# Reordered first loads, attention ends and joint roots, with the causal mask added by VectorE in the search for the row maximum

## The diff under test

The loads of the first query weights go from ACT's queue to SP's, behind x and the identity. The mask is no longer a matmul: DVE adds it to the scores, in place in PSUM, in the instruction that finds the row maximum, four instructions for one. The sums of the rows and the centring of the weights of attention 1 move from unit 5 of attention 0 to its end, and the fold that needs no centring comes first. DVE takes the projected unit before it splits the first output weights; POOL adds the rotated halves of unit 1 before it splits the second key weights, and makes the first pairs after both; later pairs and skips are dealt out otherwise. In the last units PE does an output projection and the values of the unit before earlier. In attention 1 the roots and reciprocals of both sequences are taken together, and the convolution heads are dealt out otherwise over its fill places and those of experts 0.

```diff
@@ -438,12 +438,13 @@
             sp.dma_start(self.waves[:, i, :], dram[name]).then_inc(self.raw_loaded, 16)
         sp.dma_start(self.before[:, :], dram["before"]).then_inc(self.raw_loaded, 16)
 
-    def centre(self, dve):
-
+    def row_means(self, dve):
 
         dve.wait_ge(self.raw_loaded, 16 * self.RAW_LOADS)
         self.core.settle(dve, dve.tensor_reduce(self.row_sum[:, :, :], self.raw[:, 0:2, :, :], AX.X, ALU.add))
         self.core.settle(dve, dve.tensor_scalar(self.row_mean[:, :, :], self.row_sum[:, :, :], 1.0 / D, None, ALU.mult))
+    def centre(self, dve):
+
         for i in range(2):
             for c in range(DC):
                 row = self.raw[:, i, c, :]
@@ -467,11 +468,15 @@
 
     HEAD0 = FOLDS
 
+    def of_step(self, f):
+
+        return (2, 0, 1)[f // DC], f % DC
+
     def fold(self, pe, steps, banks):
         pe.wait_ge(self.raw_loaded, 16 * self.RAW_LOADS)
         for f in steps:
             wait_from(pe, self.kept, f - 1)
-            i, m = divmod(f, DC)
+            i, m = self.of_step(f)
             out = self.core.bank[banks[f % 2]]
             if i < 2:
...
@@ -590,6 +593,8 @@
 
         sp.dma_start(x[:, :, :], dram["x"].rearrange("b s d -> s b d")).then_inc(core.x_loaded, 16)
         sp.dma_start(ident[:, :], dram["ident"]).then_inc(core.ident_loaded, 16)
+        for c in range(DC):
+            sp.dma_start(w_raw[:, 0, c, 0:GQ], w_in[0, :, c, 0:GQ]).then_inc(first_q_loaded[c], 16)
         sp.dma_start(w_raw[:, 0, :, GQ:GC], w_in[0, :, :, GQ:GC]).then_inc(first_kv_loaded, 16)
         sp.dma_start(rope[:, :, :], dram["rope"].rearrange("s (a d) -> s a d", a=4)).then_inc(core.const_loaded, 16)
         sp.dma_start(mask[:, :], dram["mask"]).then_inc(core.const_loaded, 16)
...
@@ -646,12 +651,9 @@
         def scores(m):
             pe.wait_ge(qkT_done, m + 1)
             s = ps_s[m % 2]
-
-            pe.matmul(s[:, :], ident_r[:, :], mask_r[:, :, :].rearrange("p h k -> p (h k)"), start=True, stop=False,
-                      skip_group_check=True)
             for h in range(REP):
                 last = pe.matmul(s[:, h * S:(h + 1) * S], qkT[:, m % 2, h * HD:(h + 1) * HD],
-                                 qkT[:, m % 2, GQ:GQ + HD], start=False, stop=h == REP - 1, skip_group_check=True)
+                                 qkT[:, m % 2, GQ:GQ + HD], start=True, stop=True)
             last.then_inc(scores_done, 1)
 
         def turn_probs(m):
...
@@ -707,15 +708,16 @@
             else:
                 if m + 2 < M:
                     project(m + 2)
+                if m == M - 2:
+                    project_out(m - 2)
                 turn_qk(m + 1)
+            if m >= 1:
+                weigh_values(m - 1)
             if m == M - 2:
                 scores(m + 1)
-            if m >= 1:
-                weigh_values(m - 1)
             if 2 <= m < M - 2:
                 project_out(m - 2)
 
-        project_out(M - 4)
         turn_probs(M - 2)
         fill()
         turn_probs(M - 1)
...
@@ -730,10 +732,6 @@
             act.wait_ge(xt_done, b + 1)
             copy_hi(act, xT_h[:, b, :, :].rearrange("p c s -> p (c s)"), ps_s[b][:, 0:D]).then_inc(xt_hi, 1)
 
-        def load_first_q():
-            for c in range(DC):
-                act.dma_start(w_raw[:, 0, c, 0:GQ], w_in[0, :, c, 0:GQ]).then_inc(first_q_loaded[c], 16)
-
         def split_first_q(c):
             act.wait_ge(first_q_loaded[c], 16)
...
@@ -773,7 +771,7 @@
             wait_from(act, pt_done, m - 1)
             for h in range(REP):
                 last = act.activation(pr[:, m % 2, h, :], ps_s[m % 2][:, h * S:(h + 1) * S], ACT.Exp,
-                                      bias=nmax[:, m % 2, h:h + 1], accum_out=rsum[:, m % 2, h:h + 1])
+                                      scale=-1.0, bias=nmax[:, m % 2, h:h + 1], accum_out=rsum[:, m % 2, h:h + 1])
             last.then_inc(exp_done, 1)
 
         def probs_hi(m):
...
@@ -786,15 +784,11 @@
             wait_from(act, wo_done, turn_free(m))
             copy_hi(act, oT_h[turn(m)][:, :], ps_oT[:, :]).then_inc(ot_hi, 1)
 
-        load_first_q()
+        split_first_q(0)
         for b in range(B):
             x_hi(b)
-        for c in range(DC):
-            split_first_q(c)
+        split_first_q(1)
         split_first_kv()
-        act.wait_ge(core.const_loaded, 32)
-        copy_hi(act, ident_r[:, :], ident[:, :]).then_inc(mask_split, 1)
-        copy_hi(act, mask_r[:, :, :], mask[:, :].unsqueeze(1).to_broadcast([P, REP, S])).then_inc(mask_split, 1)
         copy_qk(0)
         split_q(1)
         split_kv(1)
...
         pool.memset(core.minus_half[:, :], -0.5).then_inc(core.half_set, 1)
         pool.wait_ge(core.half_set, 1)
         core.norm_gpsimd(pool, 0)
         split_kv(0)
+        add_rotated(1)
+        split_kv(1)
+        values_lo(0)
         ahead.pairs(pool, range(0, EARLY_PAIRS))
-        split_kv(1)
-        add_rotated(1)
-        values_lo(0)
         for m in range(M):
             normalise(m)
             if m + 2 < M:
...
@@ -930,8 +924,10 @@
 
         def row_max(m):
             dve.wait_ge(scores_done, m + 1)
-            dve.tensor_reduce(nmax[:, m % 2, :], ps_s[m % 2][:, :].rearrange("p (h k) -> p h k", h=REP), AX.X, ALU.max,
-                              negate=True).then_inc(max_done, 1)
+            for h in range(REP):
+                s = ps_s[m % 2][:, h * S:(h + 1) * S]
+                last = dve.tensor_tensor_reduce(s, s, mask[:, :], -1.0, LARGEST, ALU.add, ALU.min, nmax[:, m % 2, h:h + 1])
+            last.then_inc(max_done, 1)
 
         def recip(m):
             dve.wait_ge(exp_done, m + 1)
...
@@ -975,16 +971,12 @@
                 probs_lo(m - 1)
             if m in (1, 3):
                 split_q(m // 2 + 2)
-            if m == M - 2:
-                ahead.add_skip(dve, SKIPS_AT[m])
-            if m == M - 3:
-                ahead.centre(dve)
+            ahead.add_skip(dve, SKIPS_AT.get(m, ()))
             recip(m)
+            if m + 2 < M:
+                take_projected(m + 2)
             if m == 0:
                 split_out(0)
-            if m + 2 < M:
-                take_projected(m + 2)
-                ahead.add_skip(dve, SKIPS_AT.get(m, ()))
             if 1 <= m < M - 2:
                 output_lo(m - 1)
         row_max(M - 1)
@@ -992,8 +984,10 @@
         output_lo(M - 3)
         recip(M - 1)
         probs_lo(M - 2)
+        ahead.row_means(dve)
         probs_lo(M - 1)
         output_lo(M - 2)
+        ahead.centre(dve)
         output_lo(M - 1)
 
         def before_last_unit():
...
@@ -1319,6 +1313,7 @@
             fill(B + b)
         for unit in units[0:FIRST - 1]:
             hidden_sums(*unit)
+        fill(2 * B)
         if cfg.biased:
             pe.wait_ge(sig.cell_done, 1)
             for b in range(B):
...
             turned_hi(b)
-        keep()
+        for i in range(2 * B):
+            keep(i)
         act.wait_ge(sig.exp_in, L + 1)
         for b in range(B):
             last = act.activation(ex[:, b, :], logits[:, b, :], ACT.Exp, bias=nmax[:, b:b + 1], accum_out=total[:, b:b + 1])
         last.then_inc(sig.exp_done, 1)
         silu(*units[0])
+        keep(2 * B)
         if cfg.biased:
             act.wait_ge(sig.turned, 1)
             act.activation(cellT[:, :], ps_cells[:, 0:T], ACT.Copy).then_inc(sig.cellT_done, 1)
...
@@ -1613,9 +1610,8 @@
         act.activation(root[:, 0, 0:1], ident[:, 0:1], ACT.Sqrt)
 
     def scalar(act, fill):
-        def take_root(b):
-            act.wait_ge(norm2_done, b + 1)
-            act.activation(root[:, b, :], norm2[:, b, :], ACT.Sqrt).then_inc(root_done, 1)
+        def copy_q(b):
+            act.activation(qk[:, b, 0:D], ps_qk[b][:, 0:D], ACT.Copy).then_inc(q_copied, 1)
 
         for b in range(B):
             act.wait_ge(xt_done, b + 1)
@@ -1624,11 +1620,14 @@
         for b in range(B):
             act.wait_ge(qk_done, b + 1)
             act.activation(sq[:, b, :], ps_qk[b][:, :], ACT.Square).then_inc(sq_done, 1)
-            act.activation(qk[:, b, 0:D], ps_qk[b][:, 0:D], ACT.Copy).then_inc(q_copied, 1)
-        take_root(0)
+            if b == 0:
+                copy_q(b)
+        copy_q(1)
         fill(B, 0)
-        take_root(1)
-        fill(B, 1)
+        act.wait_ge(norm2_done, B)
+        act.activation(root[:, :, :], norm2[:, :, :], ACT.Sqrt).then_inc(root_done, 1)
+        for k in range(1, len(IN_ATTENTION1[B].heads)):
+            fill(B, k)
         ring.split_hi(act, Layer0.slots + 1)
         for b in range(B):
             fill(B + 1 + b)
...
 
             pool.wait_ge(q_copied, b + 1)
-            pool.wait_ge(inverted, b + 1)
+            pool.wait_ge(inverted, 1)
             q = by_frequency(qk[:, b, 0:D])
             pool.tensor_tensor(q, q, by_head(b, 0), ALU.mult).then_inc(q_scaled, 1)
         ring.split_lo_gpsimd(pool, Layer0.slots + 1)
 
     def vector(dve):
-        def invert(b):
-
-            y, a = rn[:, b, :], norm2[:, b, :]
```

(61 more changed lines are left out.)

## What the kernel has to compute

```python
x = x + _L0_attn_ref(_layernorm(x), Wq, Wk, Wv, Wo)        # 16 heads, 4 key/value groups, causal
x = x + _L0_xattn_ref(_layernorm(x), k, bias, ctx, ctx, 8) # long convolution
x = x + _L0_ffn_ref(_layernorm(x), ...)                    # 16 experts and a shared one
x = x + _L1_attn_ref(_layernorm(x), W_q, W_kv, W_o)        # Fourier values of unit length
x = x + _L1_xattn_ref(ctx, ctx, _layernorm(x), ssm_kernel, D, 8)
x = x + _L1_ffn_ref(_layernorm(x), Wr, Wg, Wu, Wd)         # 8 experts

# in _L0_attn_ref, after the rotation of q and k
scores = jnp.einsum('bhqd,bhkd->bhqk', q, k) / scale
scores = jnp.where(causal[None, None], scores, -jnp.inf)
attn = jax.nn.softmax(scores, axis=-1)

# in _L1_attn_ref
qf = jnp.fft.fft(q, axis=-1); kvf = jnp.fft.fft(kv, axis=-1)
qf = qf / jnp.sqrt(jnp.sum(jnp.abs(qf) ** 2, axis=-1, keepdims=True))
kvf = kvf / jnp.sqrt(jnp.sum(jnp.abs(kvf) ** 2, axis=-1, keepdims=True))
kvf = jnp.cumsum(kvf, axis=1)
values_hat = jnp.fft.ifft(qf * kvf, axis=-1).real
```

## Baseline

| what | value |
|---|---|
| median of 3 runs | 230.85 us (230.84 to 233.53) |
| the profiled execution, its own time | 231.91 us |
| its span on the slowest core, core 5 | 229.2 us |
| spans of the cores | 223.8 (core 6) to 229.2 us |
| mean granted TensorE clock | 0.984 on core 5, 0.999 on core 6, 0.977 on core 3 |
| busy: PE, DVE, POOL, ACT | 89%, 70%, 63%, 54% of the span |
| the chain that ended last, by engine | PE 63%, DVE 17%, issue 7%, POOL 5%, ACT 4%, DMA 3% |
| load of x, from issue to landing | 7.0 us |
| load of the first query weights, issued by ACT's queue | 2 loads of 256 KB, 6.4 us each |

### Profiler output for the unedited kernel

The page is one execution under the profiler, slowest core; times in us unless marked ns, Lnnn a source line. Parts: engine busy times, 40 slices in busy tenths (PEclk is TensorE's granted clock), DMA queues, the critical chain, the costliest instruction groups (busy, mean ns, idle before and its releaser), DMA issues.

```text
span 229.2 us, 4425 instructions; the slowest of 8 cores (223.8 to 229.2 us)
## 1 busy us (share of the span) xinstructions
PE 205.0 (89%) x1496; PEld 187.4 (82%) x1496; DVE 161.4 (70%) x364; ACT 124.7 (54%) x302; POOL 143.4 (63%) x158
## 2 busy tenths in 40 slices
PE   8398579999978899997999999998969899999993
PEld 6286468999867789896899999998747789999993
DVE  0477387679994659857699998996264876378843
ACT  2145728756568462153667667766545408676630
POOL 1143478777649689786687888777117526667731
PEclk9889979999999999999999999999999999999999
DMA  5951479970396081005245544654300401352001
GB/s 135 288 183 58 140 236 325 234 208 0 114 278 253 16 252 44 0 4 159 116 146 190 211 145 144 204 205 143 139 0 0 140 0 45 113 167 90 3 0 47
DMA packets 12261, 29.64 MB, mean 129 GB/s; under 512 B 2256, under 2 KB 5200, under 8 KB 11984
## 3 DMA queue, kind: packets, MB, share of 16 engines
q1 hardware_dynamic: 11952, 28.84, 39.0%
q10 hardware_dynamic: 288, 0.52, 1.0%
HBM read 29.10 MB, written 0.26 MB: 128 GB/s over the span
## 4 chain that ended last, share of the span: by engine, by line
PE 63%; DVE 17%; issue 7%; POOL 5%; ACT 4%; DMA 3%; POOLq 0%; ACTq 0%; DVEq 0%
PE bank L122 14%; PE bank L124 13%; PE bank L123 13%; DMA x<-in_x 3%; DVE c_oT L1098 3%; DVE taps_sb L457 2%; PE bank L1729 2%; PE bank L1576 2%; PE bank L626 1%; PE bank L629 1%; PE bank L267 1%; PE bank L627 1%; POOL a_w_l L138 1%; PE bank L380 1%; PE bank L382 1%
## 5 line engine op out<-in xcount | busy, mean ns | idle before, releaser
L138 POOL TENSOR_TENSOR f_h_l<-f_h,f_h_h 128x256 fp32r<-128x256 f32 x39 | 31.6, 812 | 24.7 <-ACT f_h_h L134 24.7
L122 PE MATMUL bank<-f_xT_h,in_h 128*128 128x256 f32 (+1 forms) x164 | 46.5, 284 | 0.0
L123 PE MATMUL bank<-f_xT_l,in_h 128*128 128x256 f32 (+1 forms) x164 | 46.2, 282 | 0.0
L124 PE MATMUL bank<-f_xT_h,in_l 128*128 128x256 f32 (+1 forms) x164 | 46.2, 282 | 0.0
L138 POOL TENSOR_TENSOR in_l<-in_raw,in_h 128x512 fp32r<-128x512 f32 x26 | 35.0, 1350 | 1.9 <-DVE xn L224 1.6
L123 PEld LDWEIGHTS bank<-f_xT_l,in_h 128*128 128x128 f32 (+1 forms) x164 | 30.9, 188 | 0.0
L122 PEld LDWEIGHTS bank<-f_xT_h,in_h 128*128 128x128 f32 (+1 forms) x164 | 30.9, 188 | 0.0
L124 PEld LDWEIGHTS bank<-f_xT_h,in_l 128*128 128x128 f32 (+1 forms) x164 | 30.8, 188 | 0.0
L134 ACT ACTIVATE in_h<-in_raw 128x1024 fp32r<-128x1024 f32 x21 | 22.2, 1057 | 14.0 <-PE bank L124 14.0
L122 PE MATMUL bank<-out_h,f_h_h 128*128 128x256 f32 (+1 forms) x82 | 25.2, 307 | 1.3 <-ACT f_h_h L134 0.9
L124 PE MATMUL bank<-out_h,f_h_l 128*128 128x256 f32 (+1 forms) x82 | 23.0, 281 | 0.0
(11 more groups left out here) (219 smaller groups left out, 595.8 us busy)
## 6 DMA issues: line engine op xcount, KB each, us to landing
in_raw<-in_L_in SPq DMA_DIRECT2D x21, 512.0 KB, 3.5
out_raw<-in_L_out SPq DMA_DIRECT2D x21, 256.0 KB, 3.8
taps_sb<-in_taps SPq DMA_DIRECT2D x2, 2048.0 KB, 12.0
a_w_raw<-in_L_attn_in SPq DMA_DIRECT2D x3, 768.0 KB, 4.3
a_wo_raw<-in_L_attn_out SPq DMA_DIRECT2D x4, 512.0 KB, 4.8
picked<-in_pick SPq DMA_DIRECT2D x1, 704.0 KB, 12.2
a_w_raw<-in_L_attn_in ACTq DMA_DIRECT2D x2, 256.0 KB, 6.4
x<-in_x SPq DMA_DIRECT2D x1, 256.0 KB, 7.0
```

Of the source, the lines that this page charges most:

```text
L122: pe.matmul(out, lh, rh, start=start, stop=False, **more)
L123: pe.matmul(out, lh, rl, start=False, stop=False, **more)
L124: return pe.matmul(out, ll, rh, start=False, stop=stop, **more)
L138: return eng.tensor_tensor(dst, src, hi.bitcast(F32), ALU.subtract)
```

## A guess before measuring

The prediction took single chains, not the sum of PE's work, to set the pace. Its terms, 2.5 + 2.0 + 0.9 - 1.2 + 0.8 + 0.5 + 1.6 + 0.4 = 7.5 us, took 230.85 to 223.3 us, range 219.5 to 227.8 us.

## Timing with the edit

Faster: a run takes 2.9% less time than it did.

The changed kernel took 224.98 us, the kernel before 231.0 us (medians of 4 runs each); the ratio is 0.971, with a 95% interval of 0.963 to 0.979. The profiled execution took 225.09 us, with a span of 223.2 us on its slowest core, core 4. In some executions, whatever the kernel, some cores of a die ran the last part of the program at a lower clock; the ratios leave out the runs that this disturbed most, and spans are compared between cores that it did not touch.

The account below looks back on a forecast made before the run.

Parts of the forecast that it names:

- The load of x: Start of the kernel: x no longer shares the DMA engines with the query weights, a gain of 0.5 us.
- The wait in units 0 and 1: First units: rotation ahead of the output weights, POOL's addition for unit 1 ahead of its split, gain about 2.5 us.
- The centring moved out of unit 5: Attention 0: row sums (1.21 us) and centring (1.14 us) move into DVE's idle time at its end, gain 2.0 us.
- Later pairs and the earlier output projection: End of attention 0: these two changes together give about 0.8 us.
- The mask: Attention 0: PE drops 0.23 us in four PE-bound units, gain 0.9 us; DVE's longer search loses 1.2 us.
- Attention 1: Joint roots, and no filling heads after the second sum matmul instead of two, bring the turn forward by 1.6 us.
- One head fewer ahead of experts 0: Ahead of experts 0: one head fewer there gives 0.4 us.
- The strongest opposing way: Attention 0: masked search takes 2 us per unit, DVE paces all eight units, 10.4 us more, ending at 233.7 us.

## Looking back

### Why the prediction was right, and where it was not

The time, 224.98 us, came within the range and near the middle forecast, 223.3 us, and the direction was right. The way there was not the one described, and that the sum came so near was in part luck. A unit below is one of the eight groups of heads and sequence in attention 0, and its search is VectorE's search for the row maximum.

**The main cause of the measured gain is that in the first 36 us TensorE no longer stands waiting for a late x, nor for the rotation in units 0 and 1, and that its clock no longer falls there on any core.** It has two parts. With the early loads alone added to the old kernel the ratio was 0.985, and with only them taken out of the new one 0.983. With the old orders of DVE and POOL in units 0 and 1 it was 0.989, against 0.971 for the whole change. So taking out the loads costs 0.012 and taking out the orders 0.018 of the 0.029; the intervals, about 0.007 to either side, overlap. In the old kernel x landed between 4.6 and 7.8 us, and on six of the eight cores the granted clock had a mean of 0.72 or less over one of the first six stretches of 6 us; in the new kernel it fell on none. Over all eight profiled executions it fell between 18 and 36 us on 12 of 24 cores with the old orders and on none of 40 with the new ones. The slowest core went from 229.2 to 223.2 us, the best from 223.8 to 222.4; on the best core the stretch between the searches of units 0 and 1 gave 2.8 us and attention 1 gave 1.1 us, and the end of attention 0 took 2.5 us back.

**The load of x: right mechanism, wrong size.** The forecast gave 0.5 us for x no longer sharing the DMA engines. It landed 2.9 us after its issue instead of 7.0, and the search of unit 0 came 2.56 us earlier on the slowest core. The step that failed is the size of this term, which was given without a working: the load's end varied by 3 us over the cores, and the latest sets the time. The core that had x first gained nothing at the start (its search of unit 0 came at 17.55 us before and at 18.22 us after). That x could land at 4.6 us, as on the fastest core, stood in the old trace. The Trainium skill says in "DMA: Bandwidth & Descriptors", section "Queues, rings and completion order", that each DMA engine goes round robin between the queues with work for it; the traces are in line with it: x took 3.8 to 7.0 us over the eight cores with a second queue's 512 KB beside it, and 2.9 to 3.7 us with its own queue alone. They do not show the turn-taking itself, nor why the cores differ so much.

**The wait in units 0 and 1: right.** Forecast 2.5 us for the rotation ahead of the output weights and POOL's addition ahead of its split. The stretch from search 0 to search 1 became 2.78 us shorter, and putting the two orders back cost 2 to 2.5 us on a core at full clock. Two things were not in the sum. The forecast had no term for the clock. On the slowest core it fell after PE's gap there, worth another 1.6 us (from search 1 to search 2 it took 7.07 us, and 5.50 us on a core whose clock stayed up after the same gap). And POOL's addition, now earlier, held up a subtraction of DVE, 2.3 us instead of 1.23; with the old orders back the search of unit 0 came 0.7 us sooner.

**The centring moved out of unit 5: failed.** The forecast was that 2.35 us of DVE's work in a stretch without a gap go into idle time, worth 2.0 us. Search 6 did come 2.4 us sooner after search 5, but search 7 did not, for a reason told with the next term, and the end of the stage grew by 2.6 us: the four centring instructions took 3.30 us instead of 1.14 and the row mean 1.73 us instead of 0.17, each held up by a subtraction of POOL, and the low part of the last output waited behind them. With the row sums and the centring left out altogether the stage's end was 2.0 us shorter, and yet the stretch from search 5 to the end of the stage took 20.5 us, where the old kernel, doing this work in unit 5, took 20.0: the work did not set the pace there. Putting it back in unit 5, with the skips where they had been, did not help either (228.11 us), as PE then waited, 2.89 us on one core, for the low part that stands behind it. The idle time in the old trace, 1.7 us before each low part, was real; the work did not fit in because its durations had been read where POOL was idle beside the centring. The Trainium skill has the rule in "SBUF — State Buffer", section "Who interferes with whom": VectorE and GpSimd share a pair of SBUF ports as an exclusive lock, which tensor_scalar can take in its faster modes and an operation with two inputs in SBUF contends for, while a reduction does not; all three kinds behaved so here (1.14 to 3.30, 1.23 to 2.30, and 1.21 us in both places).

**Later pairs and the earlier output projection, forecast 0.8 us: failed.** From search 5 to search 7 nothing was gained on either core compared (10.81 us before, 10.85 to 10.87 us after) although search 6 came 2.4 us sooner. ACT's exponentials of unit 6 are behind its copy of the turn of unit 7, and the turn waits for that unit's rotation. DVE's skips, 2.05 us, now stand ahead of this rotation, where row sums and centring had stood, so POOL added it 5.54 us after search 5 instead of 5.76. And PE's projection of unit 4 ran from 54.91 to 56.4 us, ahead of the turn, whose input was there at 55.7 us: another 0.7 us. This is read from the trace and was not run apart. Together the steps on the later part of attention 0 were forecast to gain 2.8 us and lost 2.6 us. This error was largely covered by the start, where x gave 2.1 us and the first units 2.0 us more than forecast on the slowest core.

**The mask: right.** The forecast was 0.9 us off PE and 1.2 us on DVE. With the mask back as a matmul the full-clock spans were 222.2 to 223.0 us against 222.4 to 223.2: neutral. Up to search 7 the new way gained 0.6 us, after it it lost 0.4. The four instructions took the estimated 1.1 us.

**Attention 1: right in kind, too large in size.** Forecast 1.6 us, measured 1.1 us on both cores compared; the joint roots have longer steps (the reciprocal 0.55 us instead of 0.35). **One head fewer ahead of experts 0**, forecast 0.4 us, failed and gave nothing: convolution and experts 0 together took 86.8 us, 0.2 us longer than before.

**The strongest opposing way**, a search of 2 us a unit, did not come: it took 1.1 us.

### What to carry to other kernels

- On several cores look at the spread before the sum: ask of the slowest core which load or gap made it late, since a change that only takes away the spread (here 5.4 us between the first and the last core, 0.8 us after) is worth more than one on the path of a core that is already good.
- A gap of TensorE can cost twice, once itself and once in the clock of the work behind it (here on 12 of 24 cores with the same gap); filling the gaps of the first units was worth more than taking work away.
- Before VectorE's work is moved into its own idle time, see what GpSimd does there, and whether something on the path stands behind it in VectorE's order; and see that no other work takes its old place ahead of what the next engine waits for.

### What was not expected of the hardware

- A tensor_scalar over 4 elements a partition took 0.17 us where GpSimd's subtraction was just ending (it started at 58.72 us, the subtraction ended at 58.76) and 1.73 us where one was running, and there it ended with that subtraction.
- The search with the mask, in place in PSUM, is a custom instruction of 0.29 to 0.33 us and an accumulator read of 0.14 us for 128 columns; they overlap to 0.25 us for a pair, so that four cost 0.4 us more than one reduction over 512.
- The same load of 256 KB landed between 4.6 and 7.8 us on the eight cores of one execution, when two queues were in use, and between 3.7 and 4.5 us with one.
